# Graph attention on 8 cores: fourteen tiles of the softmax denominator are summed on GpSimd instead of TensorE

**Profile.** The page is one execution under the profiler, slowest core; times in us unless marked ns, Lnnn a source line. Parts: engine busy times, 40 slices in busy tenths (PEclk is TensorE's granted clock), DMA queues, the critical chain, the costliest instruction groups (busy, mean ns, idle before and its releaser), DMA issues.

```text
span 226.3 us, 2974 instructions; the slowest of 8 cores (223.9 to 226.3 us)
## 1 busy us (share of the span) xinstructions
PE 167.0 (74%) x836; PEld 48.3 (21%) x836; DVE 153.1 (68%) x253; ACT 131.7 (58%) x138; POOL 21.5 (10%) x33
## 2 busy tenths in 40 slices
PE   0460101897964983899899999998999999999800
PEld 0220100221223120442124122222242222222300
DVE  3729018989998999923989989955707673422382
ACT  2007000795844293369787898974958787877110
POOL 4900000000000000000000000008820000000003
PEclk9999999999999699589999999999999999999965
DMA  3999999999999999999910000000100000000001
GB/s 55 168 163 167 184 182 206 202 208 178 170 175 174 170 170 173 179 170 167 168 30 0 1 1 3 0 0 0 10 1 0 0 4 0 1 3 0 0 0 46
DMA packets 3140, 19.99 MB, mean 88 GB/s; under 512 B 608, under 2 KB 692, under 8 KB 1460
## 3 DMA queue, kind: packets, MB, share of 16 engines
q0 software_dynamic: 1872, 17.04, 44.6%
q1 hardware_dynamic: 1252, 2.76, 5.0%
HBM read 36.49 MB, written 0.26 MB: 162 GB/s over the span
## 4 chain that ended last, share of the span: by engine, by line
PE 56%; DMA 17%; DVE 14%; issue 7%; ACT 2%; POOLq 1%; DVEq 1%; SPq 0%; ACTq 0%
PE acc L521 23%; PE z L502 13%; PE acc_den L535 12%; DMA ent_sb<-ent 7%; DMA mask<-adj 6%; DMA mask<-beta_row 3%; PE z L507 3%; PE z L543 2%; DVE t_max L692 2%; DVE beta_diag L231 2%; PE z L549 1%; ACT z L372 1%; DVE mask L647 1%; DVE code L620 1%; DVE t_raw L624 1%
## 5 line engine op out<-in xcount | busy, mean ns | idle before, releaser
L379 ACT ACTIVATE probs<-z,t 128x1024 f32<-128x1024 f32 x47 | 52.3, 1114 | 48.8 <-PE z L507 32.5
L521 PE MATMUL acc<-probs,ent_sb 128*64 128x512 f32 x260 | 68.6, 626 | 0.1
L372 ACT ACTIVATE z<-s_row,t 128x1024 f32<-128x1024 f32 x47 | 52.1, 1114 | 2.6 <-DVE t_max L692 2.6
L717 DVE SCALAR_TENSOR_TENSOR probs<-s_row,t_neg,z 128x1024 f32<-128x1024 f32 x18 | 23.0, 1279 | 24.8 <-PE z L502 21.0
L535 PE MATMUL acc_den<-probs,ones 128*1 128x512 f32 x260 | 35.5, 598 | 0.0
L674 DVE TENSOR_TENSOR largest<-largest,code 128x2048 bf16<-128x2048 bf16 (+1 forms) x29 | 33.7, 1162 | 0.8 <-DVE code L663 0.3
L502 PE MATMUL z<-mask,mask_weights 128*128 128x512 bf16 x46 | 14.6, 401 | 23.7 <-DVE beta_diag L231 20.9
L502 PE MATMUL z<-mask,score_weights 128*128 128x512 bf16 x84 | 23.3, 387 | 4.9 <-DMA mask<-beta_row 4.9
L663 DVE TENSOR_SCALAR code<-mask,t_col 128x1024 bf16<-128x1024 bf16 x54 | 24.2, 478 | 0.0
L382 ACT ACTIVATE probs<-probs,t_col 128x1024 f32<-128x1024 f32 x18 | 20.5, 1142 | 4.0 <-DVE probs L717 3.8
L647 DVE TENSOR_SCALAR mask<-mask 128x5120 bf16<-128x5120 bf16 x13 | 19.3, 1486 | 3.8 <-DMA mask<-adj 3.8
(11 more groups left out here) (98 smaller groups left out, 118.3 us busy)
## 6 DMA issues: line engine op xcount, KB each, us to landing
mask<-adj POOLq DMA_DIRECT2D x13, 1280.0 KB, 62.5
ent_sb<-ent SPq DMA_DIRECT2D x1, 800.0 KB, 16.8
ent_sb<-ent SPq DMA_DIRECT2D x2, 320.0 KB, 10.3
ent_sb<-ent SPq DMA_DIRECT2D x1, 640.0 KB, 15.9
x_sb<-x SPq DMA_DIRECT2D x1, 256.0 KB, 5.0
out<-probs SPq DMA_DIRECT2D x1, 256.0 KB, 2.1
mask<-beta_row SPq DMA_DIRECT2D x2, 20.0 KB
a_in<-a SPq DMA_DIRECT2D x2, 0.2 KB, 2.5
```

Of the source, the lines that this page charges most:

```text
L372: nc.scalar.activation(scores(u % Z_SLOTS), s8_row[:], ACT.Relu, bias=t_8[:, k:k + 1]).then_inc(relu_made, 1)
L379: ins = nc.scalar.activation(probs[:, SLOT[k]], scores(slot), ACT.Exp, bias=t_2[:, k:k + 1])
L521: mm = pe.matmul(acc[half * F:(half + 1) * F, :], ent_sb[:, k, :], probs[:, SLOT[k], half_cols(half)], start=(k == FIRST[s]), stop=(k == F ...
L717: nc.vector.scalar_tensor_tensor(out=probs[:, SLOT[k]], in0=s8_row[:], scalar=t_neg8[:, k:k + 1], in1=scores(Z_OF[k]), op0=ALU.max, op1=AL ...
```

**Old kernel.**

| | before |
|---|---|
| time, median of 3 runs | 227.94 us (227.49 to 228.05) |
| the profiled execution | 227.88 us |
| its span, slowest core (core 5) | 226.3 us |
| spans of the 8 cores | 223.9 to 226.3 us |
| busy: TensorE matmuls | 167.0 us (74%) |
| busy: VectorE | 153.1 us (68%) |
| busy: ScalarE | 131.7 us (58%) |
| busy: GpSimd | 21.5 us (10%) |
| `weigh` matmuls (L521), all segments | 68.6 us, x260 |
| `add_up` matmuls (L535), all segments | 35.5 us, x260 |

**Reference program.**

```python
# x (8192, 64), entity_embs (8192, 64), adj (8192, 8192) int32, ALPHA = 0.2
Wh, We = x @ W, entity_embs @ W
scores = (Wh @ a[:64, 0])[:, None] + (We @ a[64:, 0])[None, :]
e = jnp.where(scores > 0, scores, ALPHA * scores)
e = jnp.where(adj > 0, e, -9e15)
attention = jax.nn.softmax(e, axis=1)
h = jax.nn.elu(attention @ entity_embs + x)
return layernorm(x + h)            # no weights, eps 1e-5
```

**Patch.** Seven of the last segment's thirteen pairs are named in `ADDED_PAIRS`, 14 tiles in all. Their `add_up` is left out. GpSimd adds their probabilities elementwise, one tile at a time, into `p_sum` (128 x 1024 fp32, in the second half of `code`), 13 additions in a row that each wait for the one before. TensorE sums `p_sum` over the partitions once, near the end (`add_up_sums`). For these pairs a buffer of the ring is free once `weigh` is done with the pair and GpSimd has added its tiles. The entity sum on GpSimd waits for the fourth guard instead of the fifth, and its buffer moves from `code` to a part of `mask` that is no longer read.

```diff
@@ -36,6 +36,7 @@
 JOIN_AT = 5
 ACT_CODES = [3]
 ENT_SUM_AT = 47
+ADDED_PAIRS = [1, 2, 4, 5, 7, 8, 10]
 LAG = 2
 
 
@@ -79,6 +80,8 @@
             PAIR.append(pairs + i // 2)
             SLOT.append(PAIR[-1] % (RING // 2) * 2 + i % 2)
         pairs += -(-SEGMENTS[s] // 2)
+    FIRST_PAIR = PAIR[FIRST[S - 1]]
+    ADDED = [k for k in range(FIRST[S - 1], KT) if PAIR[k] - FIRST_PAIR in ADDED_PAIRS]
     ENDS_PAIR = [k + 1 == KT or PAIR[k + 1] != PAIR[k] for k in range(KT)]
 
     nc = bass.Bass("TRN2", target_bir_lowering=False)
@@ -149,7 +152,9 @@
         s_products = acc_sb[:].rearrange("p (b f) -> p b f", f=F)
         s8_diag = probs[:, RING - 3]
         t_products = code[:].bitcast(F32).rearrange("p a b n -> p (a b n)").rearrange("p (k f) -> p k f", f=F)
-        ent_parts = t_products[:, 0:CHUNK]
+        ent_home = mask[:, FIRST[1]].bitcast(F32)
+        ent_parts = ent_home[:, 0:CHUNK * F].rearrange("p (k f) -> p k f", f=F)
+        p_sum = code[:, 1].bitcast(F32).rearrange("p a n -> p (a n)")
         a_rep = den_sb[0:F, 0:2 * P].rearrange("p (c n) -> p c n", c=2)
         w_in = den_sb[0:F, 2 * P:2 * P + F]
 
@@ -206,6 +211,7 @@
         expo_made = sem("expo_made")
         probs_made = sem("probs_made")
         probs_used = sem("probs_used")
+        den_added = sem("den_added")
         den_evicted = sem("den_evicted")
         acc_evicted = sem("acc_evicted")
         sums_turned = sem("sums_turned")
@@ -299,6 +305,8 @@
 
             if PAIR[k] >= RING // 2:
                 engine.wait_ge(probs_used, PAIR[k] - RING // 2 + 1)
+                for q in [q for q in ADDED if PAIR[q] == PAIR[k] - RING // 2]:
+                    engine.wait_ge(den_added, max(ADDED.index(q), 1))
 
         @block.sync
         def _(sp):
@@ -350,8 +358,20 @@
             for c in range(NCHUNK):
                 pool.dma_start(mask[:, c * CHUNK:(c + 1) * CHUNK, :], adj[c]).then_inc(adj_in[c], 16)
             nc.gpsimd.memset(minus_half[:], -0.5).then_inc(pool_consts, 1)
-            pool.wait_ge(guard_step, GUARD_STEPS * S)
+            pool.wait_ge(guard_step, GUARD_STEPS * (S - 1))
+            pool.wait_ge(z_made, FIRST[1] + 1)
             sum_tiles()
+
+            for n, k in enumerate(ADDED):
+                pool.wait_ge(probs_made, k + 1)
+                if n == 0:
+
+                    pool.wait_ge(guard_step, GUARD_STEPS * S)
+                    continue
+                if n > 1:
+                    pool.wait_ge(den_added, n - 1)
+                before = probs[:, SLOT[ADDED[0]]] if n == 1 else p_sum
+                nc.gpsimd.tensor_tensor(p_sum, before, probs[:, SLOT[k]], ALU.add).then_inc(den_added, 1)
 
             pool.wait_ge(pool_consts, 3)
             pool.wait_ge(var_made, 1)
@@ -466,7 +486,7 @@
             def sum_entities(slot):
 
                 pe.wait_ge(ent_added, KT // CHUNK - 1)
-                pe.matmul(z[:, slot, 0], ones[:], t_products[:, 0:BANK // F], start=True, stop=True
+                pe.matmul(z[:, slot, 0], ones[:], ent_home, start=True, stop=True
                           ).then_inc(ent_summed, 1)
 
             def turn_largest(s, slot):
@@ -520,6 +540,8 @@
                 for half in range(HALVES):
                     mm = pe.matmul(acc[half * F:(half + 1) * F, :], ent_sb[:, k, :], probs[:, SLOT[k], half_cols(half)],
                                    start=(k == FIRST[s]), stop=(k == FIRST[s + 1] - 1), skip_group_check=True)
+                if k in ADDED and ENDS_PAIR[k]:
+                    mm.then_inc(probs_used, 1)
                 if k + 1 == KT:
                     mm.then_inc(weighed, 1)
 
@@ -535,6 +557,14 @@
                         mm = pe.matmul(acc_den[at:at + 1, :], ones[:, 0:1], probs[:, SLOT[q], half_cols(half)],
                                        start=(q < FIRST[s] + 2), stop=True, skip_group_check=True)
                 mm.then_inc(probs_used, 1)
+
+            def add_up_sums():
+
+                pe.wait_ge(den_added, len(ADDED) - 1)
+                for half in range(HALVES):
+                    at = half * P // 4
+                    pe.matmul(acc_den[at:at + 1, :], ones[:, 0:1], p_sum[:, half_cols(half)],
+                              start=False, stop=True, skip_group_check=True)
 
             def turn_sums(s, slot):
 
@@ -562,9 +592,10 @@
                         scored.append(q + 1)
                     if q >= LAG:
                         weigh(q - LAG)
-                        if ENDS_PAIR[q - LAG]:
+                        if ENDS_PAIR[q - LAG] and q - LAG not in ADDED:
                             add_up(q - LAG)
                     if q + 1 == KT:
+                        add_up_sums()
                         for k in range(KT - LAG, KT):
                             if ENDS_PAIR[k] and k + 1 == KT:
                                 pe.wait_ge(probs_made, KT)
```

**Estimate beforehand.** It took TensorE to set the pace from about 155 to 212 us, with ScalarE limiting a pair to about 3.2 us. About 4.9 us saved, less 0.5 for one sum, gave 4.3 us off: 223.8 us, from 221.9 to 226.6.

**Outcome.** Change in run time: +3.0%.

The changed kernel took 234.83 us (median of 4 runs, 234.05 to 235.53), against 228.0 us before (4 runs, 227.49 to 228.22): a ratio of 1.0302, 95% interval 1.0263 to 1.0341. It is 3% slower. The prediction had 223.8 us.

What follows compares the result with a forecast made beforehand.

Steps and rivals of the forecast that it cites:

- The earlier entity sum: GpSimd's entity sum, begun after the fourth guard: predicted to fall in VectorE's idle time and cost nothing.
- priced by their own length and by what they hold: Last segment: 13 GpSimd adds, 2.7 us each with the gap; last ten fit barely into 27 to 28 us.
- The strongest way to the slower side: Adds over 3.3 us make TensorE wait some 6 us, kernel ends at about 229.8 us; chance of slower 0.08.
- A 1024-column add: One GpSimd add: 0.21 us fixed plus 0.75 x 3.2, about 2.6 us, from entity-sum adds of 1.09 us.
- TensorE's gain: Last segment: adding up left out of seven pairs, at most 6.3 us off, 4.3 us expected because of ScalarE.
- the later pairs: Four later pairs of the last segment: roughly 0.62 us gained each, as ScalarE allows no pair below about 3.2 us.
- The first two added pairs: Among three early pairs, between matmuls of other kinds where ScalarE has more slack: 0.6 to 0.95 us gained each.
- The sum itself: Forecast total: about 4.9 us from seven pairs, less 0.5 for one sum, 4.3 us off, giving 223.8 us.

**Why the prediction was wrong.**

The main cause of the measured outcome (3% slower, 6.8 us): while GpSimd runs a tensor_tensor, VectorE's instructions with two SBUF operands, and its bf16 instructions of mask and codes, stand still until GpSimd's instruction is over. An 8-column instruction that takes 0.17 us alone took 1.85 us beside an add and ended 0.03 us after it. The instructions behind them on VectorE are late too, and with them the guard in one stretch and the tiles' exponentials in the other. Three runs show the two halves. The entity sum moved alone into the kernel before made it 1.9% slower (232.65 us against 228.08). With the sum back in its place and all adds kept, the kernel was 2.0% slower than before while the joins (seven VectorE instructions that scale and add the earlier segments' sums) lay between the tiles, and 1.3% faster (226.3 us against 229.33) once the joins came after the last tile; the late joins alone, in the kernel before, changed nothing (ratio 1.0003).

From the traces the 6.8 us add up like this, by differences between the kernels: 5.4 us between the fourth and the fifth guard, beside the early entity sum; 0.7 us won back at the fifth guard, where the sum no longer stands in VectorE's way; 4.2 us in the last segment, where the joins meet the adds and TensorE's clock falls with its waits (from the fifth even tile's exponential to the last `weigh` 36.95 us, against 32.77 us with adds of 8 columns); and 2.1 us won by TensorE's smaller work.

The steps of the prediction, one by one:

- "The earlier entity sum falls where VectorE has idle time and should cost nothing." This step failed. VectorE's idle time was before 107 us, where VectorE waits for the guard; the sum begins when the guard is made, which is just when VectorE starts on the next one: from 110 to 120 us it was busy for 9.12 of 10 us already before. Its 128x1024 bf16 code instruction went from 0.48 to about 1.0 us, the 128x5120 one of the mask from 1.49 to 1.93 us on average, and the fifth guard came 5.4 us later, counted from the fourth.
- The adds were priced by their own length and by what they hold, and what VectorE has to do beside them was left out. This failed too. The seven joins grew from 0.69 to 1.40 (scale) and 2.33 us (add) each in the changed kernel. Because the tiles' steps queue behind them, the last segment went from 62.1 to 63.5 us, where adds of 8 columns brought it to 59.3 us. Either half alone gave about 233 us, both together 234.8, less than the sum of the two losses: with the entity sum early, the last of the tiny instructions before the joins met GpSimd idle (0.17 us), with the sum late it met an add (1.85 us). The difference of the two kernels, 3.2 us in the last segment, lies in the part that holds these instructions.
- The strongest way to the slower side looked for the fault in GpSimd: adds of over 3.3 us, "slowed by VectorE beside it". The adds took 2.36 to 2.43 us on average. In the changed kernel one of VectorE's steps waited 2.5 us for an add and one exponential 0.6 us, and with the joins out of the way the whole adds cost nothing. What cost time was the slowing the other way, of VectorE by GpSimd.
- A 1024-column add was put at 2.6 us, 2.7 us with the gap. Measured 2.36 to 2.43 us, 2.5 us with the gap: about a tenth too high. The entity sum's adds, from which it was worked out, took 0.96 us on average, but some were themselves held up by VectorE (up to 1.66 us, the shortest 0.86 us).
- TensorE's gain, limited by ScalarE to about 3.2 us a pair and put at 4.3 us: the mechanism held for the later pairs, but the size came out at half. With adds of 8 columns the kernel gained 3.1 us, of which 0.7 us came from the fifth guard and not from TensorE. ScalarE ran at 3.1 us a pair, but a pair whose sum stays on TensorE then took 4.10 us instead of 3.81, so 0.56 us were left for an added pair instead of 0.62. The part with the five later added pairs and the last sum shrank from 35.0 to 32.8 us. The first two added pairs, where matmuls of other kinds lie between the tiles, gave nothing instead of 1.2 to 1.9 us: their part took 21.0 us against 20.9 us before. Why they gave nothing is open.
- The sum itself slipped by 0.2 us: 4.3 us off 227.94 us is 223.6 us, and the prediction says 223.8.

The evidence stood in the trace of the kernel before, beside GpSimd's old entity sum at the fifth guard. The same 128x1024 bf16 instruction took 1.91 us there and 1.23 us at the other four guards, and an 8-column tensor_scalar beside it took 0.73 us, which with the sum out of the way took 0.17 us. Its timeline (VectorE and GpSimd):

```profile
152.58 0.86 POOL L346 TENSOR_TENSOR code<-ent_sb 128x320 f32<-128x320 f32 x1 [141.50 <-DVE beta L696]
152.61 1.91 DVE L231 TENSOR_TENSOR beta_diag<-ident_bf,beta 128x1024 bf16<-128x1024 bf16 x1 [0.24 <-DVE beta L696]
...
160.57 0.73 DVE L765 TENSOR_SCALAR no_edge<-t_all 128x8 f32<-128x8 f32 x1
```

In the kernel with all adds and the joins after the last tile VectorE began 30 ns ahead of GpSimd at the same place, and the roles are exchanged:

```profile
153.35 1.23 DVE L237 TENSOR_TENSOR beta_diag<-ident_bf,beta 128x1024 bf16<-128x1024 bf16 x1 [0.24 <-DVE beta L727]
153.38 1.92 POOL L354 TENSOR_TENSOR mask<-ent_sb 128x320 f32<-128x320 f32 x1 [142.52 <-DVE beta L727]
```

Whichever began first took its own time, 0.86 or 1.23 us, and the other took 0.7 to 1.1 us more, 0.14 us less than what was left of the first. In the changed kernels GpSimd waits for one more semaphore ahead of the sum, which may be what turned the order; no run here takes that wait out alone.

The Trainium skill, on the page "SBUF — State Buffer", section "Who interferes with whom", states this as a rule: VectorE and GpSimd share one pair of SBUF ports, a VectorE instruction with two SBUF inputs contends with a GpSimd instruction that reads SBUF, one in a 2-port mode contends with any, and whichever comes second is blocked until the first is done, while one with a single SBUF input outside those modes does not contend. All parts that this case touches agree: joins at 2.56 and 2.67 us against 0.69, the bf16 tensor_scalar at 1.05 us against 0.48, the tile's step with one SBUF and one PSUM operand at 1281 ns beside 25 us of adds.

**What to carry to other kernels.**

Before work goes to GpSimd, list what VectorE runs in the same stretch, by operands and type: here instructions with two SBUF operands and tensor_scalars waited for whole GpSimd instructions, the one that reads PSUM and one SBUF tile did not. Look in the trace for one instruction form whose duration differs with and without GpSimd beside it. If the VectorE work that collides has slack, put it where GpSimd is idle: here that turned 2.0% slower into 1.3% faster.

**What the runs showed of the hardware.**

The wait is set by the GpSimd instruction and not by VectorE's: 8 columns took up to 1.87 us beside adds of 2.36 us, against 0.17 us alone, so making the blocked instruction small saves only its own length. Cutting the seven joins from 512 to 8 columns took the kernel from 232.97 to 230.07 us; moving them whole behind the last tile took it to 1.3% under the kernel before.

GpSimd's tensor_tensor of fp32 took 0.20 us for 8 columns and 2.36 us for 1024. The Trainium skill, "GPSIMD Engine Reference", section "Performance versus the Vector engine", gives 4497 ns for 2048 columns, and a line through the two measured lengths comes to 0.20 + 2040 x 0.00213 = 4.5 us, an estimate that agrees; no run here had that length.

A delay of a few microseconds on VectorE reached TensorE's clock. With the entity sum behind the fifth guard, all adds kept and the joins between the tiles, TensorE stood idle for 4.2 us, and in that stretch of 5 us (busy for 1.23 us) the mean granted clock was 0.65, in the next 0.67, between the levels of 1.2 GHz (0.5) and 2.4 GHz (1.00). Four records of score matmuls took 1.88 us there instead of about 1.0.

A tensor_reduce on VectorE took 0.21 us beside an add, as it does alone, while the two-operand instructions before and behind it waited for the add's end.
